# A multi-channel attention layer between two feed-forward blocks: the opening and the first cells in new orders by batch, values staged by GpSimd

**Profile.** The page is one execution under the profiler, slowest core; times in us unless marked ns, Lnnn a source line. Parts: engine busy times, 40 slices in busy tenths (PEclk is TensorE's granted clock), DMA queues, the critical chain, the costliest instruction groups (busy, mean ns, idle before and its releaser), DMA issues. The chain is left out here.

```text
span 538.9 us, 8503 instructions; the slowest of 8 cores (531.7 to 538.9 us)
## 1 busy us (share of the span) xinstructions
PE 442.3 (82%) x3362; PEld 178.4 (33%) x3362; DVE 478.6 (89%) x650; ACT 473.4 (88%) x400; POOL 35.7 (7%) x93
## 2 busy tenths in 40 slices
PE   8998768986876698776777988879887888788997
PEld 6565523322322223222222332223222222124564
DVE  4676489899999999999999999999999999998555
ACT  3556678999998999999999999999999999995443
POOL 7333100000000000000000000000000000000311
PEclk9999579989999999999999998888888888888888
DMA  5000000000000000000000000000000000000001
GB/s 152 2 2 0 0 2 1 1 1 1 1 1 0 1 0 2 2 1 0 1 1 1 0 2 2 0 1 1 1 0 1 0 2 2 1 0 2 1 1 40
DMA packets 1913, 3.13 MB, mean 6 GB/s; under 512 B 208, under 2 KB 1488, under 8 KB 1872
## 3 DMA queue, kind: packets, MB, share of 16 engines
q1 hardware_dynamic: 1872, 2.57, 1.7%
HBM read 2.05 MB, written 0.52 MB: 5 GB/s over the span
## 5 line engine op out<-in xcount | busy, mean ns | idle before, releaser
L1089 ACT ACTIVATE ex<-st 128x2048 f32<-128x2048 f32 (+1 forms) x253 | 425.9, 1774 | 7.0 <-PE psum L1219 4.2
L1219 PE MATMUL psum<-ex,v_now 128*32 128x512 f32 x2032 | 265.1, 648 | 71.0 <-ACT ex L1089 62.0
L1219 PEld LDWEIGHTS psum<-ex,v_now 128*32 128x32 f32 x2032 | 60.4, 114 | 226.0 <-issue 125.4
L1329 DVE SCALAR_TENSOR_TENSOR frac<-frac,bits 128x2048 f32<-128x2048 f32 x21 | 48.1, 2289 | 0.4
L1336 DVE SCALAR_TENSOR_TENSOR ex<-ex,frac 128x2048 f32<-128x2048 f32 x21 | 48.0, 2287 | 0.3
L1325 DVE SCALAR_TENSOR_TENSOR ex<-frac 128x2048 f32<-128x2048 f32 x21 | 47.5, 2261 | 0.1
L1350 DVE STREAM_TRANSPOSE turned<-psum 128x512 f32<-128x512 f32 x64 | 44.8, 705 | 1.4 <-PE psum L1211 0.2
L714 PE MATMUL psum<-warm 128*128 128x512 f32 x92 | 33.4, 487 | 3.5 <-ACT shift L651 2.1
L1278 DVE TENSOR_REDUCE peak<-psum 128x4 f32<-128x1024 f32 x28 | 33.3, 1215 | 1.9 <-PE psum L722 1.9
L1292 DVE COPY st<-psum 128x1024 f32<-128x1024 f32 x28 | 33.1, 1217 | 0.0
L229 POOL TENSOR_SCALAR ln_minus_mean_c<-ln_moments_c 128x2 f32<-128x2 f32 x4 | 0.8, 192 | 437.1 <-DVE ln_moments_c L220 437.1
(11 more groups left out here) (171 smaller groups left out, 428.6 us busy)
## 6 DMA issues: line engine op xcount, KB each, us to landing
groups<-in_groups_dram SPq DMA_DIRECT2D x1, 656.0 KB, 7.3
x<-in_x_dram SPq DMA_DIRECT2D x4, 128.0 KB, 3.5
out_dram<-x SPq DMA_DIRECT2D x4, 128.0 KB, 1.9
params<-in_params_dram SPq DMA_DIRECT2D x1, 322.0 KB, 7.6
ex<-in_early_dram SPq DMA_DIRECT2D x1, 256.0 KB, 5.6
params<-in_params_dram SPq DMA_DIRECT2D x1, 128.5 KB, 2.5
params<-in_params_dram SPq DMA_DIRECT2D x1, 126.5 KB, 4.5
```

The source lines that it names most:

```text
L1089: ins = self.nc.scalar.activation(self.ex[:, slot, batches].rearrange("p b k q -> p (b k q)"), self.s.st[:, pair, c % HPP, batches].rearra ...
L1219: ins = self.nc.tensor.matmul(self.psum[STRIP * b:STRIP * (b + 1), bank, :], self.v_now[:, b, kc, h * HPP + jj, :], self.ex[:, slots[0]:sl ...
L1329: nc.vector.scalar_tensor_tensor(out=m, in0=m, scalar=QW, in1=power, op0=ALU.add, op1=ALU.mult).then_inc(self.pass_done, 1)
```

**Starting point.**

| What | Value |
|---|---|
| median of 3 runs | 537.58 us (535.39 to 538.01) |
| profiled execution, its own time | 540.68 us |
| its span, slowest core (core 0) | 538.9 us |
| spans of the 8 cores | 531.7 to 538.9 us |
| TensorE busy | 442.3 us, 82% |
| VectorE (DVE) busy | 478.6 us, 89% |
| ScalarE (ACT) busy | 473.4 us, 88% |
| GpSimd (POOL) busy | 35.7 us, 7% |
| exponentials of ScalarE (L1089) | 253 instructions, 425.9 us |
| chain that ended last | ACT 15%, DVE 10%, PE 8%, issue 4% |

**Reference program.**

```python
x = x + 0.5 * ffn(layernorm(x))
# attention on layernorm(x); Q, K, V: batch x 16 heads x 256 x 8
def wl_step(acc, wl):
    cpm, iw = wl                                  # cos(phase), weight: one per channel and head
    scores = einsum('bhqd,bhkd->bhqk', Q * cpm, K * cpm) * SCALE
    scores = scores * cos(KERR * scores * scores) # the factor is 1 in float32 where scores are small
    return acc + (softmax(scores) @ V) * iw
x = x + (sum over 16 channels / 16) @ Wo + bo
x = x + 0.5 * ffn(layernorm(x))
```

**Change tried.** The last turn of the normalised rows and its copy move into the first feed-forward block, ahead of the last tanh, and the call that loads the table of Exp moves from there to behind the second batch's masked parts. The opening's instructions are reordered by batch on TensorE, ScalarE and VectorE, with other banks of PSUM for the projections, scores and values, and without the warming matmul ahead of each round of scores. ScalarE copies one of the two heads of batch 0's scores and VectorE the other and all later ones. ScalarE works on the quarters of the first six exponentials between the parts of the opening, in an order given by `ORDER`. TensorE does the products of the first two cells for batches 0 to 2 before the last batch's quarters, with the bursts `natx` in between, and the bursts `natx` and `peakx` all come before cell 3. GpSimd stages the values of all bodies. The square sums that choose between this path and a general one are made by four GpSimd instructions and one matmul in place of one and two (left out below, as are new semaphores, the calls from `build`, and the general path).

```diff
@@ -382,6 +391,8 @@
                 self.layer3(pe, t - 1)
             if t + 1 < STEPS:
                 self.turn(pe, t + 1)
+            if t == STEPS and guard:
+                self.turn(pe, STEPS)
             if t == 5 and guard:
                 pe.wait_ge(self.g_act, 6)
                 guard.sums(pe)
...
@@ -416,9 +427,8 @@
                 act.wait_ge(self.l3_ready, u + 1)
                 nc.scalar.activation(s.h3[0:ST * STRIP, u % 2, :], s.psum[0:ST * STRIP, self.L3, 0:P], ACT.Gelu,
                                      bias=col(p, "b3")[0:ST * STRIP, :]).then_inc(self.h3_ready, 1)
-            if t == STEPS + 1 and exp_call is not None:
-                nc.scalar.activation(exp_call, s.minus_half[:, 0:1], ACT.Exp)
+            if t == STEPS + 1 and more:
+                self.put(act, STEPS, False)
             if 1 <= t <= STEPS:
                 u = t - 1
                 act.wait_ge(self.l2_ready, u + 1)
...
@@ -506,15 +516,20 @@
                 self.put_vector(dve, u + 3)
             if u == 4 and guard:
                 guard.flag(dve)
+            if u == STEPS - CHUNKS - 1 and guard:
+                guard.factors(dve)
             if next_norm and u >= STEPS - CHUNKS:
+                if u == STEPS - 1:
+                    opening.keep_maxima(dve, 0)
+                    next_norm.normalise_vector(dve, 2)
+                    opening.split_parts(dve, 1)
                 dve.wait_ge(self.x_ready, k + 1)
                 next_norm.statistics(dve, k)
-                if k:
+                if k in (1, 2):
                     next_norm.normalise_vector(dve, k - 1)
-                if k == 1:
-                    guard.factors(dve)
+                if k == 2:
+                    opening.split_parts(dve, 0)
         if next_norm:
-            opening.split_parts(dve, 0)
             next_norm.normalise_vector(dve, CHUNKS - 1)
...
-    PROJECTED = (0, 2, 4, 0)
-    SCORES = (6, 2, 4, 0)
-    VALUES = 6
+    PROJECTED = (0, 2, 4, 6)
+    SCORES = (0, 2, 0, 2)
+    VALUES = 2
     def __init__(self, nc, ctx, s, ffn, next_norm):
...
     def natural_scores(self, pe, b):
         pe.wait_ge(self.split, 2 * b + 2)
-        keep_warm(self.nc, self.s, self.psum[:, self.PROJECTED[b], :], 1)
         natural_scores(self.nc, self.s, self.pair(self.PROJECTED[b]), 0, b).then_inc(self.natural, 1)
     def turn_maxima(self, pe, b):
...
@@ -599,42 +612,50 @@
         ins.then_inc(self.turned, 1)
     def scores(self, pe, b):
+        pe.wait_ge(self.peak_ready, b + 1)
         if b == 0:
             pe.wait_ge(self.rows_set, 1 + HPG)
-            pe.wait_ge(self.ffn.ft_ready, STEPS + CHUNKS)
-        pe.wait_ge(self.peak_ready, b + 1)
-        keep_warm(self.nc, self.s, self.psum[:, self.SCORES[b], :], 1)
+        elif b == 2:
+            pe.wait_ge(self.st_first, 1)
+            pe.wait_ge(self.st_kept, 1)
+        elif b == 3:
+            pe.wait_ge(self.kept_values, 1)
         turned_scores(self.nc, self.s, self.pair(self.SCORES[b]), 0, b).then_inc(self.scored, 1)
     def tensor(self, pe):
         ffn = self.ffn
-        ffn.turn(pe, STEPS)
         pe.wait_ge(self.s.groups_loaded, 16)
-        keep_warm(self.nc, self.s, self.psum[:, 0, :], 2)
         self.project(pe, 0)
         ffn.turn(pe, STEPS + 1)
         keep_warm(self.nc, self.s, self.psum[:, 2, :], 1)
         self.project(pe, 1)
+        self.natural_scores(pe, 0)
+        pe.wait_ge(ffn.tanh_ready, STEPS)
+        keep_warm(self.nc, self.s, self.psum[:, 4, :], 3)
+    def tensor_rest(self, pe):
+        ffn = self.ffn
+        self.turn_maxima(pe, 0)
         ffn.turn(pe, STEPS + 2)
-        pe.wait_ge(ffn.tanh_ready, STEPS)
-        keep_warm(self.nc, self.s, self.psum[:, 4, :], 4)
-        self.natural_scores(pe, 0)
+        self.scores(pe, 0)
+        self.natural_scores(pe, 1)
         self.project(pe, 2)
-        ffn.turn(pe, STEPS + 3)
-        self.turn_maxima(pe, 0)
-        self.natural_scores(pe, 1)
-        self.scores(pe, 0)
-        self.project(pe, 3)
         self.turn_maxima(pe, 1)
         self.scores(pe, 1)
+        ffn.turn(pe, STEPS + 3)
         self.natural_scores(pe, 2)
+        self.project(pe, 3)
+        self.turn_maxima(pe, 2)
+        self.natural_scores(pe, 3)
+        self.scores(pe, 2)
         self.values(pe)
-        self.turn_maxima(pe, 2)
-        self.scores(pe, 2)
-        self.natural_scores(pe, 3)
         self.turn_maxima(pe, 3)
         self.scores(pe, 3)
-        pe.wait_ge(self.st_kept, BATCH)
+    def tensor_general(self, pe):
+        for b in (2, 3):
+            self.ffn.turn(pe, STEPS + b)
...
-        act.wait_ge(self.scored, b + 1)
-        self.nc.scalar.copy(self.s.st[:, 0, :, b, :], self.pair(self.SCORES[b])).then_inc(self.st_kept, 1)
-    def scalar(self, act):
-        ffn = self.ffn
-        ffn.put(act, STEPS, False)
+    def keep_first_scores(self, act):
+        act.wait_ge(self.scored, 1)
+        self.nc.scalar.copy(self.s.st[:, 0, 0, 0, :], self.psum[:, self.SCORES[0], :]).then_inc(self.st_first, 1)
+    def put(self, act, b):
+        self.ffn.put(act, STEPS + b, False)
+    def scalar(self, act, exp_call):
         self.high_parts(act, 0)
-        ffn.put(act, STEPS + 1, False)
+        self.put(act, 1)
         self.high_parts(act, 1)
-        ffn.put(act, STEPS + 2, False)
-        self.high_parts(act, 2)
-        ffn.put(act, STEPS + 3, False)
-        self.keep_turned(act, 0)
...
-    def keep_scores_dve(self, dve, b):
+    def keep_scores(self, dve, b):
         dve.wait_ge(self.scored, b + 1)
-        self.nc.vector.tensor_copy(self.s.st[:, 0, :, b, :], self.pair(self.SCORES[b])).then_inc(self.st_kept, 1)
-    def vector(self, dve):
-        self.keep_maxima(dve, 0)
-        self.split_parts(dve, 1)
+        heads = slice(0 if b else 1, HPP)
+        self.nc.vector.tensor_copy(self.s.st[:, 0, heads, b, :], self.pair(self.SCORES[b])[:, heads, :]
+                                   ).then_inc(self.st_kept, 1)
+    def vector_rest(self, dve):
         self.keep_maxima(dve, 1)
+        self.keep_scores(dve, 0)
         self.split_parts(dve, 2)
-        self.keep_scores_dve(dve, 1)
+        self.keep_scores(dve, 1)
         self.keep_maxima(dve, 2)
         self.split_parts(dve, 3)
+        self.keep_maxima(dve, 3)
+        self.keep_scores(dve, 2)
         self.keep_values(dve)
-        self.keep_scores_dve(dve, 2)
-        self.keep_maxima(dve, 3)
-        self.keep_scores_dve(dve, 3)
+        self.keep_scores(dve, 3)
+    def vector_general(self, dve):
+        dve.wait_ge(self.ffn.ft_ready, STEPS + CHUNKS)
...
       ("nat", (10, 11, 12, 12, 16, 17, 20, 20)), ("peak", (22,)), ("st0", (24, 24, 28, 28)))
-AT_FIRST = (("natx", (0, 0, 1, 1)), ("peakx", (2, 2)), ("st1", (3, 3, 4, 4)), ("k", (5,)), ("q", (6,)), ("v", (8,))) + AT[5:]
+AT_FIRST = (("natx", (0, 0, 0, 0)), ("peakx", (0, 0)), ("st1", (3, 3, 4, 4)), ("k", (5,)), ("q", (6,)), ("v", (8,))) + AT[5:]
...
     SPLIT = SLOTS
+    ORDER = ((0, 1, 4, 5, 2, 3),) + (tuple(range(SLOTS)),) * 3
     OUT_BANKS = (0, 1, 3, 4)
...
+        for i in range(BODIES):
+            first, last = i == 0, i == BODIES - 1
+            if not first:
+                pool.wait_ge(self.cell_done, i * CELLS)
+                self.stage(self.nc.gpsimd, 1)
+            if not last:
+                pool.wait_ge(self.cell_done, i * CELLS + PAIR_CELLS)
+                pool.wait_ge(self.work_used, bursts_before(i) + place("v", 0, first, last) + 1)
+                self.stage(self.nc.gpsimd, 0)
...
+    def quarter(self, act, scale, b, turn):
+        ins = self.exponentials(act, scale, turn, slice(b, b + 1))
+        if b < BATCH - 1:
+            ins.then_inc(self.quarter_done, 1)
+        else:
             ins.then_inc(self.exp_done, 1)
+    def scalar_first(self, act, scale):
+        opening = self.opening
+        opening.keep_turned(act, 0)
+        opening.put(act, 2)
+        opening.keep_first_scores(act)
+        act.wait_ge(opening.st_first, 1)
+        self.quarter(act, scale, 0, 0)
+        opening.high_parts(act, 2)
+        opening.keep_turned(act, 1)
+        for turn in (1, 4, 5):
+            self.quarter(act, scale, 0, turn)
+        opening.put(act, 3)
+        act.wait_ge(opening.st_kept, 1)
+        for turn in (2, 3):
+            self.quarter(act, scale, 0, turn)
+        opening.high_parts(act, 3)
+        opening.keep_turned(act, 2)
+        act.wait_ge(opening.st_kept, 2)
+        for turn in self.ORDER[1]:
+            self.quarter(act, scale, 1, turn)
+        act.wait_ge(opening.st_kept, 3)
+        for turn in self.ORDER[2]:
+            if turn == self.ORDER[2][1]:
+                opening.keep_turned(act, 3)
+            self.quarter(act, scale, 2, turn)
+        act.wait_ge(opening.st_kept, BATCH)
+        for turn in self.ORDER[3]:
+            self.quarter(act, scale, 3, turn)
     def scalar(self, act):
         scale = act.alloc_register("channel_scale")
         act.wait_ge(self.guard.factors_ready, 1)
```

(128 more changed lines are left out.)

15 lines of the change are left out of this document (7 added, 8 removed).

**Estimate beforehand.** The prediction took ScalarE's nearly full run of exponentials as the bound, with VectorE having to keep pace. Terms 1.3 + 2.4 + 2.8 - 1.0 = 5.5 us took 537.6 to 532.1 us, range 528.0 to 536.5.

**After the run.** The edit cost 0.56% of the run time.

| What | Before | After |
|---|---|---|
| median time | 537.57 us | 540.35 us |
| ratio, 95% interval | | 1.0056, 1.0038 to 1.0074 |
| profiled execution, its own time | 540.68 us | 539.85 us |
| its span, slowest core | 538.9 us | 538.1 us |
| spans of the 8 cores | 531.7 to 538.9 us | 535.6 to 538.1 us |

The change costs 2.8 us. The two profiled executions don't show it on their slowest cores: that of before lay 3 us above its median, and its cores 0 to 3 had a mean granted clock of 0.88 to 0.90. Core 5, whose clock was alike in both, shows 3.1 us.

The account below looks back on a forecast made before the run.

Parts of the forecast that it names:

- What bounds the kernel: Long middle of the span: ScalarE and VectorE nearly full, 98.6 and 98.5 of 100 us between 120 and 220 us.
- The opening, 1.3 us from the table load and 2.8 us from the waits for turned maxima: Start of ScalarE's run: hidden table load gains 1.3 us; dropped warming matmuls and earlier batch 0 exponentials recover 2.8 of 5.0.
- Nearly all of the 2.65 us: ScalarE's wait for the first cell's products: doing three batches' products before the last quarters gains 2.4 of 2.65 us.
- 1.0 us lost: First cells: VectorE's queue of maxima, copies and first passes stays as long and holds them up, costing 1.0 us.
- VectorE freed of 4.1 us of staging: VectorE drops six copies of 0.40 us and six of 0.29 us to idle GpSimd, letting it hold the 5.5 us lead.
- The way to the other side that the prediction named: First cells: TensorE slow without warming, GpSimd delaying VectorE; gain eaten, 3 us added, 540.5 us; over 0.5% slower, chance 0.08.

**Why the prediction was wrong.**

The prediction said 532.1 us, 5.5 us faster; the kernel took 540.35 us for 537.57, 2.8 us slower (ratio 1.0056, 1.0038 to 1.0074). The main cause: in the first cells the new orders on VectorE and TensorE make VectorE idle 7.5 us ahead of the maxima of the next pair of heads and run the passes of its own first exponential only after them, so that the score copies for that pair come late, TensorE stands 6.61 us at them with a cell's products behind, its granted clock falls to half meanwhile, and ScalarE waits 7.74 us for that cell's slot. With both orders put back, and all else of the change kept, the kernel took 534.43 us (0.9937 of the time before, 0.9908 to 0.9965).

- **What bounds the kernel: right.** ScalarE's run of exponentials sets the end. From its thirteenth whole exponential on it ran the same in both kernels, 41 in 73.99 us and 176 in 316.99 us, and in all eight kernels that were run the span after that point was 434.9 to 435.6 us on the cores compared.
- **The opening, 1.3 us from the table load and 2.8 us from the waits for turned maxima: right in direction, a little too large.** The last batch's quarters of the exponentials started 4.2 us earlier on core 0 (64.11 us for 68.33), but 0.8 us of that were there already at the next-to-last tanh (37.50 us for 38.32), ahead of all that the sum priced. From that tanh to these quarters 26.6 us passed for 30.0, and 26.5 for 29.6 on the mean of the eight cores: 3.4 and 3.0 us gained for the 4.1 forecast. The table load now ends before the maxima that ScalarE waits for next, so its 1.28 us are hidden. The waits ahead of the copies of turned maxima fell from 4.98 to 2.94 us (0.21, 1.21 and 1.52), 2.0 us and not 2.8.
- **"Nearly all of the 2.65 us" wait for the first cell's products back: wrong.** It grew to 3.87 us on core 0, and over the eight cores it was 2.4 to 3.9 us where it had been 2.3 to 2.7. I took it that products done ahead for three batches leave only a quarter of the work. But the four batches of a cell run side by side in four column groups of the array: a whole cell's 16 records took 1.92 us, and the 4 records of the last batch alone 1.90 us. The split saved no time at the end and put 6.17 us of products ahead of the next maxima. With whole-cell products put back alone the wait was 1.8 to 2.1 us. The Trainium skill, TensorE: Matmul & The Clock Gate, Part 3: Packing small matmuls — row/col tiling, has matmuls on different tiles of the array overlap and measures a speedup of 2.38 times for three column tiles. The trace agrees that they overlap, with 1.92 us for four groups and 1.90 us for one.
- **"1.0 us lost" to VectorE's queue in the first cells: the step that turned the sign.** Between the first and the thirteenth whole exponential 31.56 us passed where 24.49 had, 7.1 us lost (6.1 us on the mean of the eight cores). The price came from the amount of VectorE's work, which indeed stayed the same; but what counts in a queue that works in order is what stands ahead of the copies that TensorE waits for. Before the change the 4.8 us of the first three passes filled VectorE's time between maxima; after it they stood behind all of these, and from its first maxima for the next pair of heads to the score copies it took 22.2 us for 14.2. By an estimate from the rows of TensorE, 2.9 us of the wait of 7.74 us then came from the lower clock (a cell's products took 3.64 us for 1.92), which the prediction had only as a matter of the warming matmuls. The order could be read from the diff: the cells of two kinds of bursts go to 0, and the passes planned for cell 0 come after the bursts of cell 0. With VectorE's order put back alone the wait fell from 7.74 to 4.92 us and the time to 538.10 us; with only this order put into the kernel before, the same stretch grew from 24.5 to 29.96 us, to 28.8 to 30.0 us on all eight cores, and the time to 543.37 us. TensorE's order has its part too: with VectorE's order put back, whole-cell products took the stretch from 27.2 to 27.8 us down to 23.1 to 24.8 us.
- **The sum with what was measured:** 4.2 us gained up to the last quarters, 1.2 us lost at the first cell (3.87 - 2.65), 7.1 us lost up to the thirteenth: 4.1 us later on core 0. On core 5 it was 2.6 us (101.77 for 99.13), and with 0.4 us more behind the thirteenth its span grew by 3.1 us; the times differ by 2.8.
- **VectorE freed of 4.1 us of staging, "which lets it hold the lead": no help, and a cost of some 0.4 us.** With the staging put back on VectorE the kernel took 539.58 us, ScalarE's long runs were as long, and the span after the thirteenth exponential was 434.9 to 435.2 us for 435.3 to 435.7. VectorE had no trouble keeping pace either way: with both orders put back the run that started 4.8 us earlier than in the kernel before (94.38 for 99.13 us) was as free of gaps.
- **The way to the other side that the prediction named, a slower TensorE without warming matmuls and GpSimd in VectorE's way, at 540.5 us: near in time (537.6 + 3 would be 540.6), wrong in cause.** With the warming matmuls put back the kernel took 544.07 us, not less, and the wait of 7.74 us stood unchanged. GpSimd's copies cost the 0.4 us above. A slower TensorE did have a part, but through its wait for VectorE, and putting the warming back didn't take that away.

What stays open: what decides when the clock falls in the opening. It differs from core to core, and the time goes by the slowest of eight. With VectorE's order put back alone the kernel took 538.10 us, though its profiled execution, the fastest of ten (536.35 us), has a span of 534.6 us: in six others the slowest core took 536.2 to 536.7 us, at a mean granted clock of 0.964. That these were cores on which the clock fell early is likely but not shown.

**What to carry to other kernels.**

When a diff moves instructions between steps of a plan, write out the new order of each in-order queue around the first wait that matters, and price what now stands ahead of the awaited instruction; equal work in another order cost 5.5 us on the core compared (about 4.5 us on the mean of eight), about as much as the whole gain that was looked for. Fill an engine's waits with work that nobody waits for yet, but end that work before the copy that frees another engine's banks: a TensorE that is kept waiting can come back at half its clock, as it did here. And before splitting matmuls that run side by side in column groups, look at whether one of them alone is any shorter than all four.

**What the runs showed of the hardware.**

The clock granted to TensorE in the opening differs from core to core in one execution and can be worth more than the change. With the warming matmuls put back, one core had 0.96 of the full clock (2.4 GHz) between 50 and 60 us and another 0.50, which is 1.2 GHz, and their first whole exponentials started at 68.05 and 75.39 us. On the second core the clock fell at about 47 us, where the projection's group of four records took 2.04 us that had taken 1.13 us at 41 us and took 1.13 us at 47 us on the first core; in the changed kernel, without the warming, it fell at about 50 us on core 0. Both cores run the same instructions, so these alone don't decide when the clock falls.

GpSimd's staging beside VectorE's passes isn't free; with it the span was some 0.4 us longer here. Its 128x256 scaling took 0.41 us at 61.61 us, while VectorE was idle, 0.41 us again at 127.20 us beside a transpose out of PSUM, and up to 2.45 us beside VectorE's passes. VectorE's 128x2048 mask pass (`frac<-bits`), 1.23 us long, took up to 1.52 us; with the staging on VectorE it took 1.23 us at most. From the timelines of GpSimd and VectorE after the change:

```profile
126.63 0.61 POOL L1098 COPY v_now<-v_next 128x512 f32<-128x512 f32 x1 [63.69 <-PE psum L1291]
127.20 0.41 POOL L1101 TENSOR_SCALAR v_const<-v_next 128x256 f32<-128x256 f32 x1
...
235.62 2.44 POOL L1101 TENSOR_SCALAR v_const<-v_next 128x256 f32<-128x256 f32 x1
...
235.21 2.58 DVE L1444 SCALAR_TENSOR_TENSOR frac<-frac,bits 128x2048 f32<-128x2048 f32 x1
```

VectorE's pass of 2.58 us has a median of 2.29 us in this kernel. GpSimd's scaling ends at 238.06 us, 0.27 us after the pass (237.79 us), so all but the end of its 2.44 us ran beside that pass.

The Trainium skill, SBUF — State Buffer, section SBUF: two separate sides, says that these two engines share a pair of ports under an exclusive lock, which the instruction that starts first keeps to its end, where VectorE's instruction has two inputs in SBUF and GpSimd's reads SBUF. This pass has two such inputs, and the trace agrees in kind: 0.41 us alone, 2.44 us with an end just behind the pass.
